# Group one of the opening convolution on the rows of x as they lie

**Trace summary.** How to read it: one execution, slowest core, us unless ns; L and a number is a source line. 1 busy time by engine, 2 the same in 40 slices (tenths; PEclk the granted TensorE clock), 3 DMA queues, 4 the chain that set the end, 5 groups by cost and what they waited for, 6 DMA issues and landing times.

```text
span 1635.6 us, 25610 instructions
## 1 busy us (share of the span) xinstructions
PE 1516.9 (93%) x10442; PEld 806.2 (49%) x10472; DVE 656.3 (40%) x1365; ACT 529.3 (32%) x906; POOL 731.7 (45%) x662
## 2 busy tenths in 40 slices
PE   3889999999999999999999999999999999988772
PEld 3445444545545454454454455555555455565531
DVE  3432213243322442511132337464655647474463
ACT  1323211131311111111142436353644546354432
POOL 1432323324243332424334456565666666565442
PEclk9999989999999999999999999999999999999885
DMA  9331303123040312207030001110101110000000
GB/s 255 90 103 61 92 26 110 46 76 79 1 132 15 98 40 67 79 17 207 1 106 7 10 2 31 39 30 15 49 15 42 29 41 16 14 23 14 15 26 13
DMA packets 107658, 87.34 MB, mean 53 GB/s; under 512 B 51072, under 2 KB 83440, under 8 KB 107543
## 3 DMA queue, kind: packets, MB, share of 16 engines
q1 hardware_dynamic: 100631, 82.74, 17.7%
q10 hardware_dynamic: 6912, 2.96, 0.7%
HBM read 57.34 MB, written 26.94 MB: 52 GB/s over the span
## 4 chain that ended last, share of the span: by engine, by line
PE 81%; DVE 5%; ACT 5%; DMA 3%; issue 2%; POOL 2%; SPq 1%; POOLq 0%; ACTq 0%; DVEq 0%
PE hidden_bank L1623 14%; PE outs_bank L1634 9%; PE outs_bank L1440 8%; PE outs_bank L1442 8%; PE outs_bank L1441 8%; PE hidden_bank L1440 6%; PE hidden_bank L1441 6%; PE hidden_bank L1442 6%; PE aux_bank L1474 4%; PE outs_bank L1705 2%; PE aux_bank L1440 1%; PE aux_bank L1442 1%; PE aux_bank L1441 1%; DMA x_shifted<-x_padded_low 1%; DMA x_padded_low<-x_low 1%
## 5 line engine op out<-in xcount | busy, mean ns | idle before, releaser
L1008 POOL TENSOR_TENSOR hidden_low<-hidden,hidden_high 128x512 f16<-128x512 f32 x128 | 156.2, 1220 | 488.9 <-DVE hidden_high L1415 488.9
L888 ACT ACTIVATE hidden<-hidden_bank,b 128x512 f32<-128x512 f32 x128 | 88.0, 687 | 581.6 <-PE hidden_bank L1442 580.8
L1440 PE MATMUL hidden_bank<-condT_high,w_high 128*128 128x512 f16 x512 | 197.8, 386 | 8.2 <-ACT hidden L888 4.8
L1441 PE MATMUL hidden_bank<-condT_low,w_high 128*128 128x512 f16 x512 | 197.7, 386 | 0.0
L1442 PE MATMUL hidden_bank<-condT_high,w_low 128*128 128x512 f16 x512 | 197.3, 385 | 0.0
L1415 DVE CAST hidden_high<-hidden 128x512 f16<-128x512 f32 x128 | 59.8, 467 | 339.9 <-ACT hidden L888 339.8
L1440 PE MATMUL outs_bank<-w_high,hidden_high 128*128 128x512 f16 x512 | 194.3, 380 | 0.0
L1441 PE MATMUL outs_bank<-w_low,hidden_high 128*128 128x512 f16 x512 | 194.2, 379 | 0.0
L1442 PE MATMUL outs_bank<-w_high,hidden_low 128*128 128x512 f16 x512 | 194.0, 379 | 0.0
L972 POOL TENSOR_TENSOR hidden_low<-hidden,hidden_high 128x512 f16<-128x512 f32 (+3 forms) x99 | 104.0, 1050 | 185.5 <-ACT hidden_high L840 185.4
L1623 PE MATMUL hidden_bank<-condT_high,oct_gate 128*128 128x512 f16 (+3 forms) x396 | 137.8, 357 | 9.9 <-ACT b_rows L827 8.9
(11 more groups left out here) (242 smaller groups left out, 2677.7 us busy)
## 6 DMA issues: line engine op xcount, KB each, us to landing
x_between<-x SPq DMA_DIRECT2D x8, 1024.0 KB, 4.3
x<-x_between SPq DMA_DIRECT2D x8, 1024.0 KB, 5.2
out<-x SPq DMA_DIRECT2D x32, 256.0 KB, 2.0
x<-in_x SPq DMA_DIRECT2D x7, 1024.0 KB, 5.4
row_bias<-cond_bias SPq DMA_DIRECT2D x22, 256.0 KB, 3.7
x_shifted<-x_padded_high SPq DMA_DIRECT2D x32, 130.0 KB, 2.5
x_shifted<-x_padded_low SPq DMA_DIRECT2D x32, 130.0 KB, 3.0
x_shifted<-x_padded_high SPq DMA_DIRECT2D x32, 129.8 KB, 2.9
```

Of the source, the lines that this page charges most:

```text
L888: nc.scalar.activation(h32[:, f % 2, :], hid_bank[f % 2][:, :], ACT.Gelu_apprx_tanh, bias=h.b1[:, f:f + 1], scale=1.0 / WS).then_inc(s_act ...
L1008: nc.gpsimd.tensor_tensor(hid[1][:, f % 3, :], h32[:, f % 2, :], hid[0][:, f % 3, :], ALU.subtract).then_inc(s_hl0, 1)
L1440: nc.tensor.matmul(out_ap, left[0], right[0], start=start and k == 0, stop=False)
L1441: nc.tensor.matmul(out_ap, left[0], right[1], start=False, stop=False)
```

**Old kernel.**

| | us |
|---|---|
| median of three runs | 1640.69 |
| the profiled execution, its time | 1637.64 |
| the profiled execution, its span | 1635.6 |
| TensorE busy | 1516.9 (93%) |
| VectorE busy | 656.3 (40%) |
| ScalarE busy | 529.3 (32%) |
| GpSimd busy | 731.7 (45%) |

**Task.**

```python
def _L0_cond_ref(x, c, weight, c_weight, bias):      # x (128, 32, 512), c (128, 128)
    out = lax.conv_general_dilated(x, weight, window_strides=(1,), padding=[(4, 4)],
              dimension_numbers=('NCH', 'OIH', 'NCH'), feature_group_count=4)   # 9 taps, 8 inputs a group
    ctx = jnp.einsum('nd,od->no', c, c_weight)
    return out + ctx[:, :, None] + bias[None, :, None]

x = x + _L0_ffn_ref(_L0_cond_ref(x, cond_128, ...), ...)   # gelu(. @ (512, 2048) + b) @ (2048, 512) + b
x = x + _L1_ffn_ref(_L1_cond_ref(x, ...), ...)             # three more layers, not touched
x = x + _L2_ffn_ref(_L2_cond_ref(x, ...), ...)
x = x + _L3_ffn_ref(_L3_cond_ref(x, ...), ...)
```

**Patch.** Group one no longer goes through HBM. Matrices of 128 by 128, one for each of the 9 taps and with the 32 by 32 tap matrix four times on the diagonal, are built from the weights: a product with a mask on VectorE, nine transposes, four copies for the high and four subtractions for the low part. Each tile of x is then convolved from where it lies in SBUF, in four blocks of 128 columns with 9 taps of three matmuls. The bias rows of group one come from a matmul of ones with the products of embedding and weight, and one of a single row for the fixed bias. The four tiles have areas of PSUM of their own. The order of the weight pieces, of the splits and of the old tap matrices (used from group two on) changes with it, a table of ScalarE is loaded earlier by an activation of one column, and the rows of the output bias are loaded from SyncE's queue.

```diff
+    opening = Room(nc, both.at)
+    h.blk = [opening.take(f"conv_block_{s}", [P, TAPS, P], F16) for s in ("high", "low")]
+    h.tapd = opening.take("tap_rows", [C, TAPS, P], F32)
+    h.tapmask = opening.take("tapmask", [C, P], F32)
...
-            return outs_bank[:, 2 * D:4 * D] if m in (1, 3) else aux[:, :]
+            return aux[:, :]
+
+        def first_area(t):
+
+            return (mix_bank, small_bank, out_bank[0], out_bank[1])[t]
+
+        def row_bias_in(n):
+
+            return 16 * (n // 2 + n % 2)
...
             for p in range(3):
                 piece(p)
-            for t in range(GT):
-                sp.wait_ge(s_xs0, t + 1)
-                for s in range(2):
-                    sp.dma_start(rows(h.xpad[s], 0)[:, t, :], xs[s][:, t, :]).then_inc(s_xp0[t], 16)
-                if t == 1:
-                    sp.wait_ge(s_xp0[0], 32)
-                    shift_tile(0, 0)
-            sp.wait_ge(s_xp0[1], 32)
-            shift_tile(0, 1)
-            piece(3)
-            piece(4)
-            for t in (2, 3):
-                sp.wait_ge(s_xp0[t], 32)
-                shift_tile(0, t)
-                piece(3 + t)
+            sp.dma_start(h.b2[:, :], a["L0_ffn_output_b"].partition_broadcast(P)).then_inc(s_b, 16)
+            for p in range(3, 7):
+                piece(p)
...
-            act.wait_ge(s_pre, 2)
+            act.wait_ge(s_blkmm, 1)
+            act.wait_ge(s_blkzero, 1)
+            for j in range(JB):
+                at = slice(j * C, j * C + C)
+                nc.scalar.copy(h.blk[0][at, :, at], hid_bank[0][at, 0:TAPS * C].rearrange("p (k o) -> p k o", o=C)
+                               ).then_inc(s_blkh, 1)
+            act.wait_ge(s_ctx, 1)
+            act.dma_start(h.bias[0].rearrange("(b o) -> b o", o=C), h.ctxb[:, :]).then_inc(s_ctxout, 16)
+            weight_high(0)
+            weight_high(1)
+            act.wait_ge(s_ctxout, 16)
+            act.dma_start(rowb[:, 1, :], h.bias[0].rearrange("(g r) -> g r", r=GR)[1].partition_broadcast(P)
+                          ).then_inc(s_rowb[1], 16)
+            cond(0, 0)
+            act.wait_ge(s_pre, 3)
             nc.scalar.copy(h.conv[:, :, 0, :], out_bank[2][:, 0:STEPS * C].rearrange(
                 "p (g o) -> p g o", o=C)).then_inc(s_convh, 1)
-            weight_high(0)
-            act.wait_ge(s_ctx, 1)
-            act.dma_start(h.bias[0].rearrange("(b o) -> b o", o=C), h.ctxb[:, :]).then_inc(s_ctxout, 16)
-            weight_high(1)
+            cond(0, 1)
             weight_high(2)
-            act.wait_ge(s_ctxout, 16)
-            for g in range(2):
-                act.dma_start(rowb[:, g, :], h.bias[0].rearrange("(g r) -> g r", r=GR)[g].partition_broadcast(P)
-                              ).then_inc(s_rowb[g], 16)
-            for c in range(KD):
-                cond(0, c)
+            cond(0, 2)
+            cond(0, 3)
...
-            nc.gpsimd.memset(h.tapin[:, :, :, :, :], 0.0)
...
+            for v in h.blk:
+                ins = nc.gpsimd.memset(v[:, :, :], 0.0)
+            ins.then_inc(s_blkzero, 1)
...
+                if n == 0:
+                    dve.wait_ge(s_cmm, m + 1)
+                    wait(dve, s_cl, m - 1)
+                    dve.wait_ge(s_rowb_first, 1)
+                    nc.vector.tensor_tensor(by_chunk(c32[:, s, :]), by_chunk(first_area(c)),
+                                            rowb[:, 0, c * P:(c + 1) * P].unsqueeze(1).to_broadcast([P, KD, P]), ALU.add
+                                            ).then_inc(s_cread, 1)
+                    return
...
-            dve.wait_ge(s_zero, 1)
-            first_split(0)
-            first_split(1)
             dve.wait_ge(s_in, 64)
             dve.wait_ge(s_const, 5)
+            masks = h.tapmask[:, :].rearrange("p (q c) -> p q c", c=CGRP)
+            taps = h.tapw[:, :].rearrange("p (c k) -> p k c", k=TAPS)
+            nc.vector.tensor_tensor(h.tapd[:, :, :].rearrange("p k (q c) -> p k q c", c=CGRP),
+                                    taps.unsqueeze(2).to_broadcast([C, TAPS, P // CGRP, CGRP]),
+                                    masks.unsqueeze(1).to_broadcast([C, TAPS, P // CGRP, CGRP]), ALU.mult
+                                    ).then_inc(s_tapd, 1)
+            dve.wait_ge(s_pre, 1)
+            nc.vector.tensor_copy(h.embT[:, :], out_bank[0][:, 0:P]).then_inc(s_emb, 1)
+            nc.vector.tensor_copy(h.cwT[:, :], out_bank[1][:, 0:C]).then_inc(s_emb, 1)
+            first_split(0)
+            dve.wait_ge(s_blkh, JB)
+            for j in range(JB):
+                at = slice(j * C, j * C + C)
+                ins = nc.vector.tensor_tensor(h.blk[1][at, :, at],
+                                              hid_bank[0][at, 0:TAPS * C].rearrange("p (k o) -> p k o", o=C),
+                                              h.blk[0][at, :, at], ALU.subtract)
+            ins.then_inc(s_blkl, 1)
+            dve.wait_ge(s_emb, 2)
+            nb = GR // C
+            nc.vector.tensor_copy(h32[0:1, 1, :].rearrange("p (b o) -> p b o", o=C),
+                                  h.fside[0:1, :].unsqueeze(1).to_broadcast([1, nb, C]))
+            nc.vector.tensor_tensor(h32[:, 0, :].rearrange("p (b o) -> p b o", o=C),
+                                    h.embT[:, 0:nb].unsqueeze(2).to_broadcast([P, nb, C]),
+                                    h.cwT[:, :].unsqueeze(1).to_broadcast([P, nb, C]), ALU.mult).then_inc(s_ctxin, 1)
+            first_split(1)
+            dve.wait_ge(s_pre, 2)
+            nc.vector.tensor_tensor(h.ctxb[:, :], out_bank[3][:, 0:C], h.fside[:, :], ALU.add).then_inc(s_ctx, 1)
+            first_split(2)
+            first_split(3)
+            dve.wait_ge(s_ctxmm, 1)
+            nc.vector.tensor_copy(rowb[:, 0, :], hid_bank[1][:, :]).then_inc(s_rowb_first, 1)
+            dve.wait_ge(s_tapzero, 1)
             for w in range(2):
                 for k in range(SHIFTS):
                     taps = h.tapw[:, :].rearrange("p (c k) -> p k c", k=TAPS)[:, k::SHIFTS, :]
@@ -1388,25 +1442,17 @@
                     ins = nc.vector.tensor_tensor(
                         h.tapin[:, 0:n, w, k, :].rearrange("p g (q c) -> p g q c", c=CGRP),
                         taps.unsqueeze(2).to_broadcast([C, n, C // CGRP, CGRP]),
-                        h.tapmask[:, :].rearrange("p (q c) -> p q c", c=CGRP).unsqueeze(1).to_broadcast(
-                            [C, n, C // CGRP, CGRP]), ALU.mult)
+                        masks[:, 0:C // CGRP, :].unsqueeze(1).to_broadcast([C, n, C // CGRP, CGRP]), ALU.mult)
             ins.then_inc(s_tapin, 1)
-            dve.wait_ge(s_pre, 1)
-            nc.vector.tensor_copy(h.embT[:, :], out_bank[0][:, 0:P]).then_inc(s_emb, 1)
-            nc.vector.tensor_copy(h.cwT[:, :], out_bank[1][:, 0:C]).then_inc(s_emb, 1)
-            first_split(2)
+            weight_low(0)
+            cond(0, 0)
+            weight_low(1)
+            cond(0, 1)
             dve.wait_ge(s_convh, 1)
             nc.vector.tensor_tensor(h.conv[:, :, 1, :], out_bank[2][:, 0:STEPS * C].rearrange(
                 "p (g o) -> p g o", o=C), h.conv[:, :, 0, :], ALU.subtract).then_inc(s_convl, 1)
-            first_split(3)
-            dve.wait_ge(s_pre, 3)
-            nc.vector.tensor_tensor(h.ctxb[:, :], out_bank[3][:, 0:C], h.fside[:, :], ALU.add).then_inc(s_ctx, 1)
-            weight_low(0)
-            weight_low(1)
-            cond(0, 0)
-            cond(0, 1)
+            cond(0, 2)
             weight_low(2)
-            cond(0, 2)
             cond(0, 3)
...
-                pe.wait_ge(s_x3[m % 2], 64 * (m // 2 + 1))
+                pe.wait_ge(s_x3[m % 2], 64 * (m // 2 - 1))
...
+            def first_cond(t):
+                pe.wait_ge(s_xs0, t + 1)
+                for k in range(KD):
+                    for g in range(TAPS):
+                        lo = k * P + g
+                        ins = passes(first_area(t)[:, k * P:(k + 1) * P],
+                                     [([v[:, t, lo:lo + P] for v in xs], [v[:, g, :] for v in h.blk])],
+                                     start=g == 0, stop=g == TAPS - 1)
+                ins.then_inc(s_cmm, 1)
+
             pe.wait_ge(s_in, 64)
             pe.wait_ge(s_const, 3)
             nc.tensor.transpose(out_bank[0][:, 0:P], h.emb[:, :], ident[:, :])
             nc.tensor.transpose(out_bank[1][:, 0:C], h.cw[:, :], ident[0:C, 0:C]).then_inc(s_pre, 1)
+            pe.wait_ge(s_tapd, 1)
+            for g in range(TAPS):
+                ins = nc.tensor.transpose(hid_bank[0][:, g * C:(g + 1) * C], h.tapd[:, g, :], ident[0:C, 0:C])
+            ins.then_inc(s_blkmm, 1)
+            pe.wait_ge(s_emb, 2)
+            matmul(out_bank[3][:, 0:C], h.embT[:, :], h.cwT[:, :]).then_inc(s_pre, 1)
+            pe.wait_ge(s_zero, 1)
+            pe.wait_ge(s_blkl, 1)
+            first_cond(0)
+            pe.wait_ge(s_ctxin, 1)
+            nc.tensor.matmul(hid_bank[1][:, :], h.ones[:, :], h32[:, 0, :], start=True, stop=False)
```

(42 more changed lines are left out.)

**Outcome.** About level: a run takes 0.23% more time than it did.

The changed kernel takes 1642.24 us (median of 20 runs, 1638.27 to 1646.9) against 1638.92 us for the kernel before on the same chips. The ratio is 1.0023, with a 95% interval of 1.0012 to 1.0034: about 3.8 us slower (2.0 to 5.6). The profiled execution has a span of 1639.5 us, 3.9 us more than before.

What follows compares the result with a forecast made beforehand. TensorE paces the kernel from group two onward; the change acts on the opening, before layer 0's wide matmuls. 1640.7 + 3.3 (later start) - 0.8 (clock credit) = 1643.2 us, 8 times in 10 between 1639.5 and 1647 us.

Steps and rivals of the forecast that it cites:

- What sets the start of the wide matmuls: Opening, layer 0: wide matmuls wait for group one's four convolved tiles; they would start at 46.6 us, 3.3 us later.
- The sum: Group one's convolution: 24.2 us for 432 matmuls, plus 2.1 and 2.4 us, from about 15.2 to 43.9 us.
- slow start: Start of group one's convolution: first 4.4 us at about half the rate, costing 2.1 us.
- the ones and the transposes: TensorE in the opening: two matmuls of ones and five old transposes add some 2.4 us, an estimate.
- The way to the first matmul: Before the convolution: inputs land at 8.86 us, then product, transposes, copies and subtractions; convolution starts at about 15.2 us.
- the product of taps and mask: Building the block matrices before the convolution: one product of 1152 elements, put at 1.5 us.
- the credit for a warm start: First eight wide matmuls: a TensorE busy until just before may start fast, worth up to 1.5 us, half counted.
- Weight pieces: Pieces behind the fifth are paced by the chunks in both kernels, so nothing is given back later.

Runs made afterwards that it cites:

- the four other kernels whose traces are quoted above: Changed kernel with bias rows through HBM (0.9989), 46 extra matmuls (1.0018), or HBM bias rows plus two of three matmuls (0.9948); kernel before with group one's convolution doubled (1.0042).

**Why the prediction was right.**

**What sets the start of the wide matmuls.** The prediction said that TensorE's own work would take the place of the waits for transfers, and that the end of this work would move the whole kernel. That is the main cause of the outcome. Before, TensorE worked 13.6 us on the four tiles between 20.34 and 39.87 us and stood still for the other 5.9 us, waiting for shifted tiles. After, it begins at 16.05 us, 4.3 us earlier, but works 28.4 us without a stop, to 44.43 us. Behind the last tile the add takes one instruction in place of two, which saves 0.7 us (2.71 us in place of 3.38). So the wide matmuls start 3.89 us later (47.14 us in place of 43.25), and the kernel is 3.8 us slower (ratio 1.0023, 1.0012 to 1.0034). With one of three convolution matmuls left out, the kernel took 0.9962 (0.9945 to 0.9978) of the time before. With the bias rows fetched through HBM on top of that, the wide matmuls started at 37.37 us and the kernel took 0.9948 (0.9928 to 0.9968) of the time before: the sign turns with TensorE's work.

**The sum.** 432 matmuls at 0.056 us each, plus 2.1 us for a slow start and 2.4 us for the ones and the transposes, gave 28.7 us; 28.4 us were measured. The matmuls of ones and five transposes took 2.39 us (0.91 + 1.05 + 0.43). The slow start was put at 4.4 us long, a cost of 2.1 us, and lasted about 3.1 us, a cost of some 1.4 us: 28 matmuls started 0.107 us apart up to 19.1 us, at a granted clock that reads 1.00, and the rest 0.056 us apart. The Trainium skill, page "TensorE: Matmul & The Clock Gate", section "Wait — 56ns, not 53.3ns?", gives 106.7 and 55.6 ns between starts of 128 columns at the lower and the higher clock. The trace agrees with both numbers. The two matmuls of ones, 512 columns of full float32, took 0.91 and 1.05 us. The page "FP8 and Floating Point Precision" of the Trainium skill, section "TensorE Precision Notes", has full float32 as four passes. By that and the 0.22 us between wide matmuls, one would take 0.88 us, an estimate; the trace is close to it for the first and 0.17 us above it for the second.

**The way to the first matmul** was put at 15.2 us and was 16.05 us. The term that was too small is the product of taps and mask on VectorE: 1.5 us forecast, 2.15 us measured for 1152 elements a partition. The same product in the kernel before took 0.416 us for 160 elements and 0.352 us for 128, so 2.0 ns for each further element; that gives 2.4 us for 1152, an estimate, and would have been nearer. The small inputs also landed 0.2 us later (9.05 us in place of 8.86). The nine transposes (1.3 forecast, 1.17 measured), the copies (1.6, 1.63) and the subtractions (1.8, 1.85) were right.

**Where a step missed: the credit for a warm start.** The prediction took off 0.8 us, half of what the first wide matmuls would save at full clock. In the changed kernel's profile they ran 0.43 us apart from 47.14 us on for seven matmuls, at a granted clock of 0.52, as before. The credit supposed a TensorE that is busy until just before them; but it stood idle for 2.71 us behind the last tile, as it had for 3.38 us in the kernel before. With 46 extra matmuls, whose result nobody reads, in that gap they did start 0.22 us apart. But a slow stretch came at 80 us in that execution, and the kernel took 1642.0 us, ratio 1.0018 (1.0003 to 1.0034), where the changed kernel had 1.0023: no gain was measured.

**Luck in the absolute number.** Without the credit the sum is 1640.7 + 3.3 = 1644.0 us. The 1640.7 us were the median of three runs of the kernel before, and the median of all 20 is 1638.92 us, 1.8 us lower. That the forecast of 1643.2 us came within 1 us of the measured 1642.24 us is so in part because the unearned credit of 0.8 us offset some of this. The change in the time, 2.5 us forecast and 3.8 us by the ratio (2.0 to 5.6), is the better measure. The forecast was a little too small: it gave a difference within 0.2% a chance of 0.50 and a slowdown over 0.2% a chance of 0.37, and the ratio is just above 0.2%, with an interval that reaches to both sides of it.

**Weight pieces.** It said that nothing would be given back later by the weights. Up to 128 us that holds in sum: the changed kernel is 4.07 us behind at 82 us and 4.13 us behind at 127.6 us, on either side of a wait for the same weight piece. In between it is not quite the same: TensorE takes up work again 4.78 us later than before (107.93 us in place of 103.15), having waited 5.6 us in place of 4.8, and wins 0.65 us back as fewer of the next matmuls run at half clock. Nothing here ties the two to each other, so that they nearly cancel is taken for chance.

**What stays open.** With the bias rows alone fetched through HBM, the wide matmuls started 1.4 us earlier than in the changed kernel, yet the time fell by 5.6 us (ratio 0.9989, 0.9977 to 1.0002). The trace puts 1.75 us of it to the clock behind the start and 2.0 us to a faster landing of one weight piece. The changed kernel, profiled a second time, showed a landing of 3.88 us in place of 6.45 with the same code, so such differences arise by chance; that all of it is chance was not shown. On top of the convolution with two of three matmuls, fetching the bias rows through HBM moved the ratio from 0.9962 only to 0.9948, some 2.3 us, though each of the two intervals reaches 2.6 to 3.3 us either way; this is nearer to the 1.4 us than to the 5.6 us. Whether the changed kernel would be level with the kernel before without the matmuls of ones is thus unsettled.

**What to carry to other kernels.**

A round trip through HBM that reshapes an operand is hidden in part behind the matmuls of the tile ahead; what can be won by leaving it out is only the waiting that the profile shows on the engine that sets the pace (here 5.9 us between tiles, and a start that comes 4.3 us earlier). Against it stands the work that the easier layout costs: block diagonal matrices fill the array with zeros, and 432 matmuls of 128 columns replaced 320 of 64. TensorE's own work on group one rose from 13.6 to 28.4 us by that, more than the 10.2 us (5.9 + 4.3) and the 0.7 us behind the last tile that were won. Count both in microseconds of the pacing engine before choosing.

**What the runs showed of the hardware that was not expected.**

- **The granted clock falls also where TensorE is never idle.** In the kernel before it reads 0.50 from 207 to 213 us, with TensorE busy for every microsecond from 200 to 220 us. What ran just ahead of the fall, and a window inside it (stretch, us, busy, granted clock, DMA share, GB/s):

```profile
204.23 3.68 PE L1434 MATMUL aux_bank<-mix_weights,attT 8*128 8x512 f32 x4
```

```profile
207.00:209.00 2.00, 2.00 (x5) 0.50 0.00 0
```

These are four float32 matmuls with weights of only 8 columns (8*128 in the row). In the profiles of the kernel before, of the changed kernel (both) and of the four other kernels whose traces are quoted above, every fall between 190 and 240 us set in during such matmuls or within 1.1 us behind them; one row of four, at 187.8 us in the kernel before, had no fall behind it. That they are the cause was not tried.
- The same 2.71 us without work was followed by wide matmuls at half clock in the changed kernel (47.14 us) and at full clock with the bias rows from HBM (45.72 us). The idle stretch just ahead alone doesn't decide it.
- **Many small matmuls in a row stood still with no semaphore to wait for.** In the kernel before with every convolution matmul of group one made twice, 160 matmuls of 64 columns a tile at best 0.031 us apart, TensorE paused four times for 6.7 us in all. The pauses lie 128 matmuls apart, some 256 instructions with their weight loads, and each ended 1.3 to 1.5 us after a 16384-byte packet of the instruction queue. So the supply of instructions is the likely cause, shown by these times alone. With 80 a tile, and with 108 of 128 columns at 0.056 us, TensorE didn't pause.
- The spread of single executions, 1638.27 to 1646.9 us for the same kernel, is more than twice the 3.8 us of the change. Two profiles of it differ by 2.2 us in span.
